# A decoder layer's last stage: its tail of eight groups is spread over ScalarE, GpSimd and VectorE

## The chip, the cores and the metric

The kernel runs on one core of a Trainium2 chip. The metric is the device time of one execution in microseconds. A core has five engines that matter here, each with a queue of its own that it works off in order: TensorE (PE in the rows) for matmuls, VectorE (DVE), ScalarE (ACT), GpSimd (POOL) and SyncE (SP), which here only starts DMA transfers. Engines wait for one another on semaphores, which are counted up by the instruction that has finished.

## What is computed

One decoder layer over 64 sequences of 64 tokens with 128 features, so 4096 tokens: delta-rule attention, a gated mixture of small projections, and a transformer block whose feed-forward part picks two of eight experts for each token. Each of the three parts is added to its input and normalised. Only the end of the last part matters here:

```python
def moe_ff(x, w_gate, w1, b1, w2, b2):
    t = x.reshape(B * T, D)
    probs = jax.nn.softmax(t @ w_gate, axis=-1)
    tw, ti = lax.top_k(probs, TOP_K)
    tw = tw / jnp.sum(tw, axis=-1, keepdims=True)
    out = jnp.zeros_like(t)
    for e in range(N_EXPERTS):
        we = jnp.sum(jnp.where(ti == e, tw, 0.0), axis=-1)
        h = jax.nn.gelu(t @ w1[e] + b1[e]) @ w2[e] + b2[e]
        out = out + we[:, None] * h
...
h = x + attention(layer_norm(x, ln1_w, ln1_b), w_qkv, b_qkv, w_o, b_o)
return h + moe_ff(layer_norm(h, ln2_w, ln2_b), w_gate, w1, b1, w2, b2)
...
x = _layernorm(x + _L0_ffn_ref(x, ...), axis=-1)   # (x - mean) / sqrt(var + 1e-5)
```

So the end of the kernel is, for each token, out = layernorm(r + s0 * m0 + s1 * m1). r is the token's row so far (both residual sums are in it), m0 and m1 are the rows that its two experts gave, s0 and s1 their shares.

## The kernel before

The last stage, `moe_stage`, sorts tokens by expert and works on 39 blocks of 256 rows. TensorE multiplies, ScalarE applies the gelu, VectorE adds the second bias, and GpSimd scatters the rows with indirect DMAs to `mixed_scr` in DRAM, where the two rows of a token lie side by side. Behind the last scatter comes the **tail**, which is what the change touches. It runs over G = 8 groups of GT = 512 tokens, each as TILES = 4 tiles of 128 tokens (on the partitions) by 128 features:

- SyncE loads both expert rows of a group into `mixed[g % TL]`, with TL = 4 buffers (L1997). The load of group g, from g = 4 on, first waits until group g - 4 is combined. All eight loads stand in SyncE's queue ahead of the eight stores of `fin[g % 2]` (L2000), of which each waits for its group's normalising.
- VectorE sums each group in two passes of four instructions, one per tile (L2198): acc = m0 * s0 + r, then acc = m1 * s1 + acc. `acc` has two buffers. r is in `w["x1"]`, which holds the residual sum of all groups.
- VectorE takes mean and variance of each tile, in `LayerNorm.moments` (L819, L824, L827).
- GpSimd raises variance + eps to the power -0.5 (`LayerNorm.root`, L833), 128x4 numbers at once.
- VectorE normalises, in four instructions (`LayerNorm.normalise`, L840), one group behind: `finish(g - 1)` is written after the moments of group g. From g = 2 on it waits for the store that last read the same `fin` buffer.

The order of all of it is the order in which it is written, engine by engine; no scheduler moves anything. ScalarE and TensorE have no part in the tail. `begun`, `combined` and `o_ready` are semaphores that earlier stages have counted up to SPENT = 8, hence the sums in the waits. `mi_added`, `mi_biased` and `mi_x1_ready` are their names in the lists of instructions below, in this order; `kq_in0` and `kq_in1` are `stored`, and `kq_stored0` to `kq_stored3` are `mixed_in`.

Of the kernel before, what the change touches and what calls it, by code (L numbers as in the profile page):

```python
# [31 lines left out]
ALU = mybir.AluOpType  # L32
ACT = mybir.ActivationFunctionType
AX = mybir.AxisListType

P = 128
B, S, D = 64, 64, 128
# [4 lines left out]
G = NTOK // GT  # L42
GB = GT // S
TILES = GT // P
# [51 lines left out]
def decoder_layer(nc, a, out):  # L96
    with ExitStack() as whole:
# [62 lines left out]
        w["dealt"] = [sem("dealt0"), sem("dealt1")]  # L160
        attend_stage(nc, a, w, scr, sem)
        moe_stage(nc, a, w, scr, out, sem)


# [680 lines left out]
def group_tiles(t, g):  # L845

    return t[:, bass.ds(g * TILES, TILES), :]
# [1066 lines left out]
def moe_stage(nc, a, w, scr, out, sem):  # L1914
# [3 lines left out]
    TL = 4  # L1918
# [3 lines left out]
    SPENT = G  # L1922
    y_out = [sem(f"mo_y_out{i}") for i in range(YR)]
    x_in, mixed_in, stored = w["stored"], w["stored"], w["kq_in"]
    rows_from, stored_from = 32, 16 * 2 * HD * NCH // 2
# [4 lines left out]
    def mixed_landed(g):  # L1930
        loads = (NB - 1 - g % TL) // XR + 1
        return rows_from + 16 * loads + 16 * (g // TL + 1)

    cols = w["cols"]
    with ExitStack() as ctx:  # L1935
        def mem(name, shape, n=2, dt=F32):
            return [ctx.enter_context(nc.sbuf_tensor(f"mo_{name}{i}", shape, dt)) for i in range(n)]

        def bank(name, shape, n):
            return [ctx.enter_context(nc.psum_tensor(f"mo_{name}{i}", shape, F32)) for i in range(n)]  # L1940
# [17 lines left out]
        share, = mem("share", [P, 2, G * TILES], 1)  # L1958
# [5 lines left out]
        gel = mem("gel", [P, FC, BS])  # L1964
        y = mem("y", [P, WT, D], YR)
        mixed = mem("mixed", [P, TILES, 2, D], TL)
        acc = mem("acc", [P, TILES, D])
        fin = mem("fin", [P, TILES, D])
        ps_x = bank("ps_x", [P, 512], 2)
        ps_h = bank("ps_h", [P, 512], FC)  # L1970
        ps_y = bank("ps_y", [P, 512], 2)
        ln = LayerNorm(nc, ctx, sem, w, "mo_ln")
# [3 lines left out]
        def used(slot, j):  # L1976

            return 32 * (j // slot + 1)
# [26 lines left out]
        @block.gpsimd  # L2005
        def _(pool):
            nc.gpsimd.iota(marks[:], pattern=[[BS, MOST]], base=0, channel_multiplier=0,
                           allow_small_or_imprecise_dtypes=True).then_inc(ruled, 1)
            nc.gpsimd.iota(block_no[:], pattern=[[1, NB]], base=0, channel_multiplier=0,
                           allow_small_or_imprecise_dtypes=True).then_inc(ruled, 1)  # L2010
            nc.gpsimd.memset(below[:], 0.0).then_inc(ruled, 1)
            pool.wait_ge(ruled, SPENT + 3)
            for e in range(1, NE):
                nc.gpsimd.memset(below[:, e, 0:e], 1.0).then_inc(ruled, 1)
            for j in range(NB):
                pool.wait_ge(based, SPENT + j + 1)
                if j >= YR:
                    pool.wait_ge(y_out[j % YR], used(YR, j - YR))
                ids = rows[j % XR][:, :, D:D + 1].rearrange("p n o -> p (n o)")
                nc.gpsimd.tensor_copy(where[j % YR][:], ids).then_inc(indexed, 1)  # L2020
                pool.wait_ge(indexed, SPENT + j + 1)
                for n in range(WT):
                    nc.gpsimd.indirect_dma_start(  # L2023
                        out=scr["mixed_scr"][:, :],
                        out_offset=bass.IndirectOffsetOnAxis(ap=where[j % YR][:, n:n + 1], axis=0),
                        in_=y[j % YR][:, n, :], in_offset=None,
                        bounds_check=2 * NTOK - 1, oob_is_err=False).then_inc(y_out[j % YR], 16)
            for g in range(G):
                ln.root(pool, w["halfpow"], g % 2, g)

        @block.tensor
        def _(pe):
# [44 lines left out]
        @block.scalar  # L2077
        def _(act):
            nc.scalar.activation(ratio[:], w["margin"][:], ACT.Exp).then_inc(exped, 1)
            act.wait_ge(b1_turned, SPENT + 1)  # L2080
            nc.scalar.copy(b1[:], ps_h[0][:, 0:NJ]).then_inc(b1_ready, 1)
            act.wait_ge(b1_ready, SPENT + 1)
            act.wait_ge(planned, SPENT + 1)

            def stage(j, e):
                if j >= 2:
                    act.wait_ge(lifted, SPENT + (j - 1) * FC)
                nc.scalar.activation(wt_lo[j % 2][:], w["w1_lo"][:, bass.ds(e * FC, FC), :], ACT.Identity
                                     ).then_inc(w_low_in, 1)

            expert = act.value_load(plan[0:1, 0, 0:1], min_val=0, max_val=NE - 1)
            stage(0, expert)
            for j in range(NB):
                if j + 1 < NB:
                    following = act.value_load(plan[0:1, 0, j + 1:j + 2], min_val=0, max_val=NE - 1)
                    stage(j + 1, following)
                for c in range(FC):
                    act.wait_ge(lifted, SPENT + j * FC + c + 1)
                    if j >= 2:
                        act.wait_ge(lowered, SPENT + j - 1)  # L2100
                    nc.scalar.activation(gel[j % 2][:, c, :], ps_h[c][:, 0:BS], ACT.Gelu_apprx_tanh,  # L2101
                                         bias=b1[:, bass.ds(expert * FC + c, 1)]).then_inc(gelued, 1)
                expert = following

        @block.vector
        def _(dve):
            def after(k):
# [30 lines left out]
                                           op0=ALU.mult, op1=ALU.add).then_inc(stepped, 1)  # L2138
# [42 lines left out]
                    add_base(j - 2, experts[j - 2])  # L2181
            add_base(NB - 1, experts[NB - 1])

            def finish(g):
                if g >= 2:
                    dve.wait_ge(stored[g % 2], stored_from + 16 * (g // 2))
                ln.normalise(dve, acc[g % 2], fin[g % 2], g % 2, g).then_inc(o_ready, 1)

            for g in range(G):
                j = g % 2  # L2190
                dve.wait_ge(mixed_in[g % TL], mixed_landed(g))
                if g >= 2:
                    dve.wait_ge(o_ready, SPENT + g - 1)
                for c in range(2):
                    for n in range(TILES):
                        t = g * TILES + n
                        inp = w["x1"][:, t, :] if c == 0 else acc[j][:, n, :]
                        last = nc.vector.scalar_tensor_tensor(out=acc[j][:, n, :], in0=mixed[g % TL][:, n, c, :],  # L2198
                                                              scalar=share[:, c, t:t + 1], in1=inp, op0=ALU.mult, op1=ALU.add)
                    last.then_inc(begun if c == 0 else combined, 1)  # L2200
                    dve.wait_ge(begun if c == 0 else combined, SPENT + g + 1)
                ln.moments(dve, acc[j], j, g)
                if g:
                    finish(g - 1)
            finish(G - 1)


# [21 lines left out]
```

## Time and profile before

| | us |
|---|---|
| median of 3 runs | 1139.7 |
| lowest and highest | 1135.99 and 1142.55 |
| the profiled execution, its own time | 1141.05 |
| its span in the profile | 1139.3 |
| of it from the first load of the tail | 1086.77 to the end |

The profile is one execution, traced by the hardware. A row of the timeline gives the start, the time from there to the end of the last instruction that it covers, the engine, the line, the operation, what it writes and reads, and a count; in brackets stands how long the engine had been idle and for whom it waited. "SPq" is the queue of SyncE: its rows are starts of DMA transfers, not their length. A row of grouped instructions gives their count, their busy time in us, the mean of one in ns, and the idle time of the engine before them with what ended it. Names are cut of digits, so x stands for x1.

### The profile page before, as it was taken

The numbers are of one execution on the slowest core, as the hardware profiler recorded it, in microseconds if no ns is written. First come the engines' busy times: TensorE is split into PE (matmuls) and PEld (weight loads), VectorE is DVE, ScalarE is ACT, GpSimd is POOL, SyncE is SP. The second block draws the span as 40 slices with busy tenths as digits, with TensorE's granted clock in tenths as the row PEclk, the third lists the DMA queues.
The fourth block names the chain that finished last, engine by engine and source line by source line (L and its number), as shares of the span: only waits on it lengthen the run. The fifth ranks groups of instructions, "written<-read, shape, count | busy, mean of one in ns | idle before, by whom it ended". The sixth has DMA issues, their size and how long they took to land. (4 is left out here: it accounts for less than half of the span.)

```text
span 1139.3 us, 19825 instructions
## 1 busy us (share of the span) xinstructions
PE 776.0 (68%) x6076; PEld 599.7 (53%) x6076; DVE 815.5 (72%) x2123; ACT 479.3 (42%) x928; POOL 565.6 (50%) x680
## 2 busy tenths in 40 slices
PE   2665246676777759989994487888887308999900
PEld 1324213333346648767773366666666308999900
DVE  0997499999946657888886288898786415555457
ACT  1785045555533235444441264555453006666500
POOL 1302356666644358778775133344445733666621
PEclk9887758878785569999998598898886558999955
DMA  9962947665501073334410500000000112222152
GB/s 160 372 274 81 290 160 205 195 179 150 148 20 38 18 148 75 75 74 97 96 28 9 151 3 1 7 21 19 19 21 21 38 38 72 72 79 73 46 155 66
DMA packets 80888, 108.04 MB, mean 95 GB/s; under 512 B 18401, under 2 KB 47380, under 8 KB 78625
## 3 DMA queue, kind: packets, MB, share of 16 engines
q1 hardware_dynamic: 70496, 79.83, 27.5%
q0 software_dynamic: 6992, 26.92, 6.2%
q8 instruction: 45, 0.74, 0.3%
q10 hardware_dynamic: 3312, 0.21, 0.2%
q14 instruction: 43, 0.34, 0.1%
HBM read 73.60 MB, written 34.24 MB: 95 GB/s over the span
## 5 line engine op out<-in xcount | busy, mean ns | idle before, releaser
L1245 POOL TENSOR_TENSOR xa_hid_lo<-xa_hid,xa_hid_hi 128x512 fp32r<-128x512 f32 x96 | 134.5, 1416 | 51.1 <-ACT xa_hid_hi L1175 50.9
L1175 ACT ACTIVATE xa_hid_hi<-xa_hid 128x512 fp32r<-128x512 f32 x128 | 79.9, 632 | 116.4 <-DVE xa_hid L1212 116.3
L699 POOL TENSOR_TENSOR qs<-state,qrep 128x512 f32<-128x512 f32 x64 | 80.7, 1270 | 66.0 <-PE ps_o L753 36.6
L1212 DVE SCALAR_TENSOR_TENSOR xa_hid<-xa_ps_h,xa_gates 128x512 f32<-128x512 f32 x128 | 85.2, 685 | 35.9 <-PE xa_ps_h L1120 28.6
L2023 POOL DMA_INDIRECT mixed_scr<-mo_y,mo_where x78 | 76.8, 984 | 42.5 <-POOL mo_where L2020 29.5
L764 PE MATMUL ps_g<-wsel,esel 128*16 128x512 f32 x64 | 42.7, 756 | 80.4 <-POOL wsel L707 80.3
L753 PE MATMUL ps_o<-qs,ident 128*128 128x256 f32 x256 | 86.6, 491 | 0.0
L753 PEld LDWEIGHTS ps_o<-qs,ident 128*128 128x128 f32 x256 | 59.6, 248 | 44.3 <-issue 33.4
L649 ACT ACTIVATE state<-ps_state 128x256 f32<-128x256 f32 x128 | 42.2, 381 | 88.4 <-DVE ps_work L723 85.2
L2101 ACT ACTIVATE mo_gel<-mo_ps_h,mo_b 128x256 f32<-128x256 f32 x156 | 61.4, 474 | 39.9 <-PE mo_ps_h L2055 39.7
L2064 PE MATMUL mo_ps_y<-bT,mo_gel 128*128 x624 | 75.9, 275 | 0.4 <-ACT mo_gel L2101 0.4
L2064 PEld LDWEIGHTS mo_ps_y<-bT,mo_gel 128*128 128x128 f32 x624 | 73.0, 192 | 0.6 <-issue 0.6
L1118 PE MATMUL xa_ps_o<-xa_hid_hi,xa_pout 128*128 128x512 f32 x128 | 52.2, 408 | 14.4 <-DVE xa_hid_lo L1217 12.5
L1687 ACT ACTIVATE at_pT<-at_ps_p 128x512 f32<-128x512 f32 x64 | 35.6, 595 | 59.7 <-PE at_ps_p L1545 59.5
L1118 PE MATMUL xa_ps_h<-xa_x_hi,xa_pin 128*128 128x512 f32 x128 | 51.9, 405 | 11.5 <-DVE xa_hid L1212 7.9
L764 PEld LDWEIGHTS ps_g<-wsel,esel 128*16 128x16 f32 x64 | 3.7, 98 | 96.3 <-POOL wsel L707 67.0
L1785 DVE TENSOR_REDUCE at_top<-at_ps_s 128x16 f32<-128x1024 f32 x32 | 38.9, 1216 | 21.6 <-PE at_ps_s L1535 21.5
L833 POOL TENSOR_TENSOR at_ln_rstd<-at_ln_var,halfpow 128x4 f32<-128x4 f32 x8 | 8.3, 1043 | 87.7 <-DVE at_ln_var L827 87.7
L1119 PE MATMUL xa_ps_h<-xa_x_lo,xa_pin 128*128 128x512 f32 x128 | 50.8, 397 | 0.0
L1120 PE MATMUL xa_ps_h<-xa_x_hi,xa_pin 128*128 128x512 f32 x128 | 50.7, 396 | 0.0
L1120 PE MATMUL xa_ps_o<-xa_hid_hi,xa_pout 128*128 128x512 f32 x128 | 50.2, 392 | 0.0
L1119 PE MATMUL xa_ps_o<-xa_hid_lo,xa_pout 128*128 128x512 f32 x128 | 50.2, 392 | 0.0
(280 smaller groups left out, 2334.9 us busy)
## 6 DMA issues: line engine op xcount, KB each, us to landing
slots_scr<-empty_rows POOLq DMA_DIRECT2D x17, 1056.0 KB, 22.9
krep<-k_scr SPq DMA_DIRECT2D x64, 256.0 KB, 4.5
qrep<-q_scr SPq DMA_DIRECT2D x64, 256.0 KB, 7.0
xa_gates<-gate_scr SPq DMA_DIRECT2D x8, 2048.0 KB, 14.2
mo_rows<-slots_scr SPq DMA_DIRECT2D x39, 132.0 KB, 2.2
mo_mixed<-mixed_scr SPq DMA_DIRECT2D x8, 512.0 KB, 4.0
k_scr<-kT SPq DMA_DIRECT2D x8, 256.0 KB, 8.9
q_scr<-qT SPq DMA_DIRECT2D x8, 256.0 KB, 10.6
```

The lines of the kernel that those rows point to most:

```text
L699: nc.gpsimd.tensor_tensor(qs[hc % 2][:, :, t % HC, :], kept[t % 2][:], qrep[c % 2][:, :, t % CH, :], ALU.mult).then_inc(qs_made, 1)
L753: last = nc.tensor.matmul(ps_o[hc % 2][:, 0:HC * B], w["ident"][:], qs[hc % 2][:, i, :, :].rearrange("p t b -> p (t b)"), start=(i == 0), ...
L764: nc.tensor.matmul(ps_g[:], esel[:, e, :, :].rearrange("p b e -> p (b e)"), wsel[e % 2][:], start=(e == 0), stop=(e == XE - 1)).then_inc(g ...
L1118: nc.tensor.matmul(out, w_hi[:, m, :], o_hi, start=start, stop=False)
L1119: nc.tensor.matmul(out, w_hi[:, m, :], o_lo, start=False, stop=False)
L1120: return nc.tensor.matmul(out, w_lo[:, m, :], o_hi, start=False, stop=stop)
L1175: nc.scalar.activation(hid_hi[m % NS][:], hid[m % NB][:], ACT.Identity).then_inc(high, 1)
L1212: nc.vector.scalar_tensor_tensor(out=hid[m % NB][:], in0=ps_h[m % NB][:], scalar=0.0, in1=gates[j][:, m // XC, :], op0=ALU.max, op1=ALU.mu ...
L1245: nc.gpsimd.tensor_tensor(hid_lo[m % NS][:], hid[m % NB][:], hid_hi[m % NS][:].bitcast(F32), ALU.subtract).then_inc(low_pool, 1)
L2023: nc.gpsimd.indirect_dma_start(out=scr["mixed_scr"][:, :], out_offset=bass.IndirectOffsetOnAxis(ap=where[j % YR][:, n:n + 1], axis=0), in_ ...
L2064: last = nc.tensor.matmul(ps_y[j % 2][:, n * P:(n + 1) * P], gel[j % 2][:, c, n * P:(n + 1) * P], w["w2"][:, bass.ds((e * FC + c) * D, D)] ...
L2101: nc.scalar.activation(gel[j % 2][:, c, :], ps_h[c][:, 0:BS], ACT.Gelu_apprx_tanh, bias=b1[:, bass.ds(expert * FC + c, 1)]).then_inc(gelue ...
```

## The change

- ScalarE makes `part` = m0 * s0, four instructions a group, into one of four new buffers.
- GpSimd adds r to `part`, one instruction of 128x512 a group (`begin_sum`). Sums 0 and 1 stand ahead of its loop, and sum g + 2 ahead of the power of group g.
- VectorE makes acc = m1 * s1 + part, the moments as before, and -mean into `minus_mean`.
- GpSimd, behind its power, multiplies -mean and the power into `centre` (128x4).
- ScalarE normalises in four instructions a group: fin = acc * rstd + centre. It scales groups 0, 1 and 2 first, and then normalises group g and scales group g + 3 in turn.

SyncE's queue stays as it is, with its eight loads ahead of its eight stores.

```diff
@@ -1964,8 +1964,12 @@
         gel = mem("gel", [P, FC, BS])
         y = mem("y", [P, WT, D], YR)
         mixed = mem("mixed", [P, TILES, 2, D], TL)
+        part = mem("part", [P, TILES, D], TL)
         acc = mem("acc", [P, TILES, D])
+        minus_mean = mem("minus_mean", [P, TILES, 1])
+        centre = mem("centre", [P, TILES, 1])
         fin = mem("fin", [P, TILES, D])
+        scaled, negated, centred = (sem("mo_" + n) for n in ("scaled", "negated", "centred"))
         ps_x = bank("ps_x", [P, 512], 2)
         ps_h = bank("ps_h", [P, 512], FC)
         ps_y = bank("ps_y", [P, 512], 2)
@@ -2025,8 +2029,21 @@
                         out_offset=bass.IndirectOffsetOnAxis(ap=where[j % YR][:, n:n + 1], axis=0),
                         in_=y[j % YR][:, n, :], in_offset=None,
                         bounds_check=2 * NTOK - 1, oob_is_err=False).then_inc(y_out[j % YR], 16)
+            def begin_sum(g):
+                pool.wait_ge(scaled, g + 1)
+                nc.gpsimd.tensor_tensor(part[g % TL][:], part[g % TL][:], group_tiles(w["x1"], g), ALU.add).then_inc(begun, 1)
+
+            begin_sum(0)
+            begin_sum(1)
             for g in range(G):
+                if g + 2 < G:
+                    begin_sum(g + 2)
                 ln.root(pool, w["halfpow"], g % 2, g)
+                pool.wait_ge(negated, g + 1)
+                pool.wait_ge(ln.rstd_done, g + (1 + ln.before))
+                if g >= 2:
+                    pool.wait_ge(o_ready, SPENT + g - 1)
+                nc.gpsimd.tensor_tensor(centre[g % 2][:], minus_mean[g % 2][:], ln.rstd[g % 2][:], ALU.mult).then_inc(centred, 1)
 
         @block.tensor
         def _(pe):
@@ -2101,6 +2118,33 @@
                     nc.scalar.activation(gel[j % 2][:, c, :], ps_h[c][:, 0:BS], ACT.Gelu_apprx_tanh,
                                          bias=b1[:, bass.ds(expert * FC + c, 1)]).then_inc(gelued, 1)
                 expert = following
+
+            def finish(g):
+                act.wait_ge(centred, g + 1)
+                if g >= 2:
+                    act.wait_ge(stored[g % 2], stored_from + 16 * (g // 2))
+                for n in range(TILES):
+                    last = nc.scalar.activation(fin[g % 2][:, n, :], acc[g % 2][:, n, :], ACT.Identity,
+                                                bias=centre[g % 2][:, n, :], scale=ln.rstd[g % 2][:, n, :])
+                last.then_inc(o_ready, 1)
+
+            act.wait_ge(weighed, SPENT + 3)
+            def scale_first(g):
+                act.wait_ge(mixed_in[g % TL], mixed_landed(g))
+                if g >= TL:
+                    act.wait_ge(combined, SPENT + g - TL + 1)
+                for n in range(TILES):
+                    t = g * TILES + n
+                    last = nc.scalar.activation(part[g % TL][:, n, :], mixed[g % TL][:, n, 0, :], ACT.Identity,
+                                                scale=share[:, 0, t:t + 1])
+                last.then_inc(scaled, 1)
+
+            for g in range(TL - 1):
+                scale_first(g)
+            for g in range(G):
+                finish(g)
+                if g + TL - 1 < G:
+                    scale_first(g + TL - 1)
 
         @block.vector
         def _(dve):
@@ -2181,28 +2225,21 @@
                     add_base(j - 2, experts[j - 2])
             add_base(NB - 1, experts[NB - 1])
 
-            def finish(g):
-                if g >= 2:
-                    dve.wait_ge(stored[g % 2], stored_from + 16 * (g // 2))
-                ln.normalise(dve, acc[g % 2], fin[g % 2], g % 2, g).then_inc(o_ready, 1)
-
             for g in range(G):
                 j = g % 2
                 dve.wait_ge(mixed_in[g % TL], mixed_landed(g))
+                dve.wait_ge(begun, SPENT + g + 1)
                 if g >= 2:
                     dve.wait_ge(o_ready, SPENT + g - 1)
-                for c in range(2):
-                    for n in range(TILES):
-                        t = g * TILES + n
-                        inp = w["x1"][:, t, :] if c == 0 else acc[j][:, n, :]
-                        last = nc.vector.scalar_tensor_tensor(out=acc[j][:, n, :], in0=mixed[g % TL][:, n, c, :],
-                                                              scalar=share[:, c, t:t + 1], in1=inp, op0=ALU.mult, op1=ALU.add)
-                    last.then_inc(begun if c == 0 else combined, 1)
-                    dve.wait_ge(begun if c == 0 else combined, SPENT + g + 1)
+                for n in range(TILES):
+                    t = g * TILES + n
+                    last = nc.vector.scalar_tensor_tensor(out=acc[j][:, n, :], in0=mixed[g % TL][:, n, 1, :],
+                                                          scalar=share[:, 1, t:t + 1], in1=part[g % TL][:, n, :],
+                                                          op0=ALU.mult, op1=ALU.add)
+                last.then_inc(combined, 1)
+                dve.wait_ge(combined, SPENT + g + 1)
                 ln.moments(dve, acc[j], j, g)
-                if g:
-                    finish(g - 1)
-            finish(G - 1)
+                nc.vector.tensor_scalar(minus_mean[j][:], ln.mean[j][:, :, 0:1], -1.0, None, ALU.mult).then_inc(negated, 1)
 
 
 # ---- launch: one core; inputs and outputs as the reference has them ----
```

On GpSimd, behind the last scatter, the kernel before has eight powers and nothing else (halfpow is a tile of -0.5; the wait is for the variance):

```order
L833 TENSOR_TENSOR mo_ln_rstd0<-mo_ln_var0,halfpow 128x4 [waits ln_var_done]
L833 TENSOR_TENSOR mo_ln_rstd1<-mo_ln_var1,halfpow 128x4 [waits ln_var_done]
```

The change has there, from the first sum to the product of group 1:

```order
L2034 TENSOR_TENSOR mo_part0<-mo_part0,x1 128x512 [waits mo_scaled]
L2034 TENSOR_TENSOR mo_part1<-mo_part1,x1 128x512 [waits mo_scaled]
L2034 TENSOR_TENSOR mo_part2<-mo_part2,x1 128x512 [waits mo_scaled]
L833 TENSOR_TENSOR mo_ln_rstd0<-mo_ln_var0,halfpow 128x4 [waits ln_var_done]
L2046 TENSOR_TENSOR mo_centre0<-mo_minus_mean0,mo_ln_rstd0 128x4 [waits ln_rstd_done,mo_negated]
L2034 TENSOR_TENSOR mo_part3<-mo_part3,x1 128x512 [waits mo_scaled]
L833 TENSOR_TENSOR mo_ln_rstd1<-mo_ln_var1,halfpow 128x4 [waits ln_var_done]
L2046 TENSOR_TENSOR mo_centre1<-mo_minus_mean1,mo_ln_rstd1 128x4 [waits ln_rstd_done,mo_negated]
```

Three sums now stand ahead of the first power, and one between each two of the following powers.

On ScalarE the kernel before ends its work of this stage with the gelu of the last block; in the change this is followed by (L2138 is the scaling, L2127 the normalising):

```order
L2138 ACTIVATE mo_part2<-mo_mixed2,mo_share0 128x128 [waits kq_stored2]
L2138 ACTIVATE mo_part2<-mo_mixed2,mo_share0 128x128 x3
L2127 ACTIVATE mo_fin0<-mo_acc0,mo_centre0,mo_ln_rstd0 128x128 [waits mo_centred]
L2127 ACTIVATE mo_fin0<-mo_acc0,mo_centre0,mo_ln_rstd0 128x128 x3
L2138 ACTIVATE mo_part3<-mo_mixed3,mo_share0 128x128 [waits kq_stored3]
L2138 ACTIVATE mo_part3<-mo_mixed3,mo_share0 128x128 x3
L2127 ACTIVATE mo_fin1<-mo_acc1,mo_centre1,mo_ln_rstd1 128x128 [waits mo_centred]
L2127 ACTIVATE mo_fin1<-mo_acc1,mo_centre1,mo_ln_rstd1 128x128 x3
```

The scaling of group 3 stands behind the normalising of group 0, and so on for the groups that follow.

On VectorE, a group in the middle before:

```order
L2198 SCALAR_TENSOR_TENSOR mo_acc0<-mo_mixed2,mo_share0,x1 128x128 [waits mi_x1_ready,kq_stored2]
L2198 SCALAR_TENSOR_TENSOR mo_acc0<-mo_mixed2,mo_share0,x1 128x128 x3
L2198 SCALAR_TENSOR_TENSOR mo_acc0<-mo_mixed2,mo_share0,mo_acc0 128x128 [waits mi_added]
L2198 SCALAR_TENSOR_TENSOR mo_acc0<-mo_mixed2,mo_share0,mo_acc0 128x128 x3
L819 BN_STATS mo_ln_stats0<-mo_acc0 128x6 [waits mi_biased]
```

and now:

```order
L2236 SCALAR_TENSOR_TENSOR mo_acc0<-mo_mixed2,mo_share0,mo_part2 128x128 [waits mi_x1_ready,mi_added,kq_stored2]
L2236 SCALAR_TENSOR_TENSOR mo_acc0<-mo_mixed2,mo_share0,mo_part2 128x128 x3
L819 BN_STATS mo_ln_stats0<-mo_acc0 128x6 [waits mi_biased]
L819 BN_STATS mo_ln_stats0<-mo_acc0 128x6 x3
L795 MEMSET idle_dve 128x1 [waits ln_stats_done]
L824 BN_AGGR mo_ln_mean0<-mo_ln_stats0 128x2 x4
L827 TENSOR_SCALAR mo_ln_var0<-mo_ln_mean0 128x4 [waits ln_mean_done]
L2242 TENSOR_SCALAR mo_minus_mean0<-mo_ln_mean0 128x4
```

One pass of four has gone; its wait for the normalising two groups back (mi_x1_ready) has stayed, and one for GpSimd's sum (mi_added) stands beside it.

## Rows read from the trace of the kernel before

**Rows 1.** Busy us in the tail: PE, PEld, DVE, ACT, POOL; PEclk, DMA share, GB/s.

```profile
1086.00:1139.30 53.30, 0.00 (x0) 0.00 (x0) 37.84 (x176) 0.00 (x0) 8.33 (x8) 0.50 0.41 118
```

**Rows 2.** Timeline of the tail (start us, us, engine, line, operation, count).

```profile
1090.77 1.14 DVE L2198 SCALAR_TENSOR_TENSOR mo_acc<-mo_mixed,mo_share,x 128x128 f32<-128x128 f32 x4 [10.37 <-DMA mo_mixed<-mixed_scr]
...
1099.48 1.14 DVE L2198 SCALAR_TENSOR_TENSOR mo_acc<-mo_mixed,mo_share,x 128x128 f32<-128x128 f32 x4
1100.65 1.14 DVE L2198 SCALAR_TENSOR_TENSOR mo_acc<-mo_mixed,mo_share,mo_acc 128x128 f32<-128x128 f32 x4
...
1103.15 0.17 DVE L827 TENSOR_SCALAR mo_ln_var<-mo_ln_mean 128x4 f32<-128x4 f32 x1
1103.23 1.11 DVE L840 TENSOR_SCALAR mo_fin<-mo_acc,mo_ln_mean,mo_ln_rstd 128x128 f32<-128x128 f32 x4
1103.40 1.03 POOL L833 TENSOR_TENSOR mo_ln_rstd<-mo_ln_var,halfpow 128x4 f32<-128x4 f32 x1 [3.93 <-DVE mo_ln_var L827]
1104.44 1.14 DVE L2198 SCALAR_TENSOR_TENSOR mo_acc<-mo_mixed,mo_share,x 128x128 f32<-128x128 f32 x4
1105.62 1.14 DVE L2198 SCALAR_TENSOR_TENSOR mo_acc<-mo_mixed,mo_share,mo_acc 128x128 f32<-128x128 f32 x4
...
1107.19 27.05 SPq L2000 DMA_DIRECT2D out_dram<-mo_fin  x8
...
1111.51 1.11 DVE L840 TENSOR_SCALAR mo_fin<-mo_acc,mo_ln_mean,mo_ln_rstd 128x128 f32<-128x128 f32 x4 [3.23 <-DMA out_dram<-mo_fin]
...
1132.72 1.11 DVE L840 TENSOR_SCALAR mo_fin<-mo_acc,mo_ln_mean,mo_ln_rstd 128x128 f32<-128x128 f32 x4 [0.20 <-POOL mo_ln_rstd L833]
```

**Rows 3.** Waits in the tail (who for whom: us in total, times, longest).

```profile
POOL mo_ln_rstd L833 <- DVE mo_ln_var L827: 39.1, 8, 9.5
...
DVE mo_fin L840 <- DMA out_dram<-mo_fin: 3.2, 1, 3.2
```

**Rows 4.** GpSimd's groups by form over the whole kernel (busy us, mean ns, idle).

```profile
L1245 POOL TENSOR_TENSOR xa_hid_lo<-xa_hid,xa_hid_hi 128x512 fp32r<-128x512 f32 x96 | 134.5, 1416 | 51.1 <-ACT xa_hid_hi L1175 50.9
...
L1395 POOL TENSOR_TENSOR x<-at_h,x 128x512 f32<-128x512 f32 x8 | 10.1, 1263 | 0.0
...
L833 POOL TENSOR_TENSOR mo_ln_rstd<-mo_ln_var,halfpow 128x4 f32<-128x4 f32 x8 | 8.3, 1041 | 39.1 <-DVE mo_ln_var L827 39.1
...
L1435 POOL TENSOR_TENSOR at_slot_f<-at_slot 128x8 f32<-128x8 f32 x8 | 1.6, 202 | 0.6
```

**Rows 5.** Timeline of ScalarE in two earlier stages, instructions back to back.

```profile
75.34 0.80 ACT L373 ACTIVATE conv<-ps_p,cols,taps 128x512 f32<-128x512 f32 x1
76.00 0.63 ACT L364 ACTIVATE xT<-ps_t 128x512 f32<-128x512 f32 x1
76.48 1.20 ACT L379 ACTIVATE bT<-ps_p,cols 128x512 f32 x1
...
79.98 0.69 ACT L371 ACTIVATE pad<-ps_p,cols 128x512 f32<-128x512 f32 x1 [1.87 <-DVE vT L393]
80.56 0.77 ACT L373 ACTIVATE conv<-ps_p,cols,taps 128x512 f32<-128x512 f32 x1
...
97.61 0.28 ACT L472 ACTIVATE sc_norm<-sc_ps_n 128x128 f32<-128x128 f32 x1 [0.77 <-PE sc_ps_n L487]
97.79 0.63 ACT L464 ACTIVATE sc_sq<-kT 128x512 f32 x1
98.32 0.61 ACT L465 ACTIVATE sc_sq<-qT 128x512 f32 x1
```

**Rows 6.** The tail's loads (L1997) and stores (L2000): us from issue to landing.

```profile
L1997 SPq DMA_DIRECT2D mo_mixed<-mixed_scr x8: 359/367/507, 1086.8 to 1106.8; - x8
...
DMA to landing us min/median/max: 3.7/4.0/7.0
...
DMA to landing us min/median/max: 2.3/2.3/4.5
```

**Rows 7.** A two-input VectorE operation beside GpSimd's (min/median/max ns).

```profile
L1217 DVE TENSOR_TENSOR xa_hid_lo<-xa_hid,xa_hid_hi x32: 679/1296/1771, 418.5 to 609.5; 128x512 fp32r<-128x512 f32 x32
```

## The prediction, made before the changed kernel had run

> **What bounds the kernel now.** I read the stretches first. The edit touches only the code behind the last matmul, and from 1086 us to the end TensorE and ScalarE do nothing, VectorE is busy 37.8 of 53.3 us and GpSimd 8.3 [rows 1]. Ahead of 1086.77 us every instruction stays as it is, so I cost the tail alone. The timeline of the tail shows its turn: one group of 512 tokens every 4.96 us (1099.48 to 1104.44), nearly all of it VectorE work: 1.14 + 1.14 us for two sums of four tiles, 1.53 us from the end of the second sum (1101.79) to the variance (1103.32), and 1.1 us for the normalising of the group before [rows 2]. The list of waits says the same from the other side: GpSimd waits 39.1 us for VectorE, and VectorE waits once for 3.2 us for a store [rows 3]. That store is the first one, and it is late for a reason that the change keeps: SP's queue holds all eight loads ahead of all stores, and the last load waits for the combined sum of group 3 (1106.76), so store 0 goes out at 1107.19 and has landed at 1111.5 [rows 2].
>
> **What moves.** Of VectorE's 4.96 us a group, one sum (1.14 plus its gap) and the normalising (1.1) leave, and one 128x4 operation of about 0.17 comes, like the one at 1103.15. VectorE alone would need about 1.17 + 1.53 + 0.2 = 2.9 us a group. The moved work goes to ScalarE (four scalings, later four normalisings) and GpSimd (a 128x512 sum and a 128x4 product besides its power). What matters is not the work but the order it stands in. On GpSimd the sum of group g+2 stands ahead of the power of group g. On ScalarE the scaling of group g+3 stands behind the normalising of group g. Put together they close a **ring**: centre(g) on GpSimd, then normalise(g) and scale(g+3) on ScalarE, then sum(g+3) on GpSimd, which stands ahead of power(g+1) and centre(g+1). No buffer breaks it, four partial sums or not: both queues are in order. The ring runs from centre(0) to centre(5), five turns, since groups 6 and 7 have no sum ahead of their power.
>
> **One turn of the ring, term by term.**
> - GpSimd: the sum is a 128x512 add of SBUF tiles, 1.26 us in the nearest row; the power 1.04; the product of 128x4 by a tile 0.20 (the 128x8 product), with 0.07 us of idle time after an earlier result of its own [rows 4]. With 0.05 of gap behind the sum: 1.26 + 0.05 + 1.04 + 0.07 + 0.20 = 2.62.
> - ScalarE has no row for an SBUF tile of 128x128 with a scale from a tile, so I build its pitch (start to start) from rows. A 128x128 from PSUM is followed 0.18 us later by the next (97.61 to 97.79). A source in SBUF adds 0.04: 512 columns have a pitch of 0.53 from SBUF (97.79 to 98.32) against 0.48 from PSUM (76.00 to 76.48). A bias from a tile adds 0.10 (79.98 to 80.56, 0.58), a scale besides it 0.08 (75.34 to 76.00, 0.66) [rows 5]. That is 0.32 for a scaling, 0.40 for a normalising; four each give 1.28 and 1.60, plus 0.1 by which the last one outlasts its pitch (0.69 us long against 0.58).
> - Two hops between the engines, 0.08 each (1103.32 to 1103.40) [rows 2], say 0.2.
> - Sum: 2.62 + 1.28 + 1.60 + 0.1 + 0.2 = **5.8 us** a turn, against 4.96 before. The other loop, normalise(g), combine(g+2), variance, power, centre, normalise(g+2), is 1.7 + 1.2 + 1.53 + 1.1 + 0.3 + 0.2 = 6.0 for two groups, and not the bound; nor is VectorE's 2.9.
>
> Bounds for the unknown ScalarE terms: from below, operands that cost nothing at this size, pitch 0.22 for both kinds, turn 4.7. From above, every instruction takes its whole length with no overlap (0.28 + 0.04 + 0.09 = 0.41 and about 0.49), and the sum on GpSimd takes 1.42, the mean of its rows beside a busy VectorE [rows 4]: turn about 6.4. I take 5.8, since the pitch comes from rows of one engine back to back, and the 0.18 from the very shape. Of the 128-element ScalarE copy the Trainium skill ("VectorE: DVE Perf Modes", section "The TRN2 errata — SBUF-src ops pay a fixed extra latency per instruction") says that it measures 350 cycles at 1.2 GHz, exposed between instructions; an estimate by that page is 0.29 us an instruction of either kind, a turn of 5.2 us and an end some 4 us earlier than mine, still within 0.5% of before. The trace has no such instruction to hold against it.
>
> **The start.** Load 0 lands at 1090.77, as before. Before, VectorE began then; now scale(0) takes 1.4 (to 1092.2), sum(0) runs to 1093.5, and combine(0) starts at 1093.6. It meets sum(1) on GpSimd: a two-input VectorE operation on SBUF took 0.68 alone but 1.30 in the median beside such a sum [rows 7]. I give combine(0) 1.8 for 1.14, so 1095.4. Three sums stand ahead of the first power; the third ends at about 1096.5 if its load has landed by 1093.7 (the loads of the tail landed 3.7 to 7.0 us after issue [rows 6]), hidden behind the variance at 1096.9. Power and product follow: centre(0) at **1098.35**. Later combines start right behind a normalising, 1.28 us ahead of the next sum, and so pass in front of it.
>
> **The sum to the end.** centre(1) = 1098.35 + 5.8 = 1104.15. normalise(1) ends 1105.95. combine(3) waits for it (its target is the tile that group 1 used), ends 1107.2; by the same 0.43 as before, store 0 goes out at 1107.63 and lands 4.3 later, 1111.95. normalise(2) waits for that, where the ring would have let it start at 1110.05: the stall of 3.2 becomes one of 1.9. Then 5.7 to centre(3) at 1117.65, and two turns to centre(5) at 1129.25. normalise(5) ends 1131.05, combine(7) 1132.3, variance 1133.8, power and centre 1135.25, normalise(7) **1137.05**. Before, the last normalising ended at 1133.83 (1132.72 + 1.11); what follows it, a store and the end, is the same. That is **3.2 us later**: the gain of 2 us a group on VectorE goes whole into the ring. The profiled execution took 1141.05 us for a span of 1139.3, so 1144.3 in its terms; its time was 1.35 above the median of the three runs, 1139.7. Against the median I say **1143 us**.
>
> **Rivals.**
> - *ScalarE is cheap at this size.* The bias and scale tiles add nothing to the pitch of 0.22. Four turns less 1.12 (the second of the five is covered by the store's stall), three normalisings on the path less 0.72, the first scaling less 0.40: 7.0 less, 3.8 us faster than before, 1136. For it: the surcharges were read at 512 columns only. Against: 0.58 and 0.66 repeat at every group there.
> - *ScalarE and GpSimd at their full lengths* (slower). No overlap between small instructions, and sums beside VectorE at 1.42 with up to 1.76 seen. The turn is then 6.4: four turns more 0.6, three normalisings more 0.3, the start 0.3 more: 3.6 more, so 6.8 us slower than before, 1146.5. It decides for a slower kernel by measure from a turn of about 6.2 on.
> - *The change does what it says.* If nothing closed the ring, VectorE would set 2.9 us a group: combine(3) at 1104.3, store 0 landed at 1109.0, combine(4) 1112, combine(7) 1120.8, the last normalising ended 1125.6, so 8.2 us faster, 1131.5. The lookahead of three groups speaks for it; the two queues, each in order, against it.
>
> **Chances.** Forecast 0.65, cheap ScalarE 0.12, full lengths 0.20, open ring 0.03. A measurement of this kernel tells about 0.5% (5.7 us) from no change: below 1134 is faster, above 1145.4 slower. Faster has the open ring and a share of the cheap case, 0.06; slower two thirds of the full lengths and an eighth of the forecast, 0.21; the rest, 0.73, is the same. The range takes in both bounds, 1136 and 1146.5, and some of the 6.5 us that three runs lay apart: 1136 to 1148.5.
>
> **What would show it.** In the new profile: centre products 5.8 us apart from the second on, but for one gap near the first stores; GpSimd's sum waiting for ScalarE's scaling, ScalarE's normalising for GpSimd's product; VectorE busy some 22 us in the tail (37.8 less 9.1 for the sum and 8.9 for the normalising, and 1.4 for the eight new operations) and waiting for ScalarE in the rest; GpSimd near 20 us; first combine at 1093.6. Wrong if the products lie 3 us apart (the ring is open), if the blocks of four on ScalarE take under 1 us or over 1.9, or if combines stretch behind sums in the middle groups.

## The result, and the profile after

| | before | changed |
|---|---|---|
| median, 20 runs each | 1139.01 us | 1142.96 us |
| lowest and highest | 1135.24 and 1143.7 | 1139.79 and 1151.65 |
| ratio, 95% interval | | 1.004, 1.0024 to 1.0056 |
| span of the profiled execution | 1139.3 | 1143.2 |
| start of the first load of the tail | 1086.77 | 1087.49 |
| tail, from there to the end | 52.5 | 55.7 |

The changed kernel is about 4 us slower. Its interval lies above 1, so this is more than noise, but it is less than the 0.5% below which the prediction called two kernels the same. The forecast was 1143 us, with "the same" as the likeliest case. The code ahead of the tail is the same, yet that first load starts between 1081.4 and 1094.5 us in the profiled executions of this study. So traces are compared here by the length of the tail, and only the ratios speak for whole runs.

The stretch from 1086 us to the end of the changed kernel (the columns are those of [rows 1]):

```profile
1086.00:1143.20 57.20, 0.00 (x0) 0.00 (x0) 23.00 (x120) 22.73 (x64) 19.84 (x24) 0.50 0.36 111
```

The 37.84 us of VectorE in [rows 1] have become 23.00, as meant, and three engines now share the work almost evenly. But each is busy for only 35 to 40% of a stretch that has grown. The waits there say why (the form of [rows 3]):

```profile
POOL mo_part L2034 <- ACT mo_part L2138: 24.1, 7, 7.0
ACT mo_fin L2127 <- POOL mo_centre L2046: 18.6, 6, 4.9
DVE mo_acc L2236 <- ACT mo_fin L2127: 17.0, 6, 5.0
...
DVE mo_acc L2236 <- POOL mo_part L2034: 13.2, 1, 13.2
...
ACT mo_fin L2127 <- DMA out_dram<-mo_fin: 4.9, 1, 4.9
```

In [rows 3] the only long waits were GpSimd's, which cost nothing, and the 3.2 us for the first store. Now GpSimd waits for ScalarE, ScalarE for GpSimd, and VectorE for ScalarE: two engines that wait for each other, which is the ring. One turn of it in the timeline, from the product of group 0 to that of group 1, with the variance of group 1 on VectorE beside it (the form of [rows 2]):

```profile
1100.42 0.20 POOL L2046 TENSOR_TENSOR mo_centre<-mo_minus_mean,mo_ln_rstd 128x4 f32<-128x4 f32 x1
1100.66 1.65 ACT L2127 ACTIVATE mo_fin<-mo_acc,mo_centre,mo_ln_rstd 128x128 f32<-128x128 f32 x4 [4.89 <-POOL mo_centre L2046]
...
1101.52 0.17 DVE L827 TENSOR_SCALAR mo_ln_var<-mo_ln_mean 128x4 f32<-128x4 f32 x1
...
1102.21 1.26 ACT L2138 ACTIVATE mo_part<-mo_mixed,mo_share 128x128 f32<-128x128 f32 x4
...
1103.55 1.26 POOL L2034 TENSOR_TENSOR mo_part<-mo_part,x 128x512 f32<-128x512 f32 x1 [2.93 <-ACT mo_part L2138]
...
1104.77 1.02 POOL L833 TENSOR_TENSOR mo_ln_rstd<-mo_ln_var,halfpow 128x4 f32<-128x4 f32 x1
...
1105.93 0.20 POOL L2046 TENSOR_TENSOR mo_centre<-mo_minus_mean,mo_ln_rstd 128x4 f32<-128x4 f32 x1
```

Each row but that of VectorE begins where the one ahead of it ends, within 0.15 us. The turn takes 5.51 us, the next 5.50 and the last 5.49 (1124.96 to 1130.45); a group of the kernel before took 4.96 [rows 2]. The variance of group 1 had been there since 1101.69, over 3 us before its power at 1104.77. The power waited for nothing of its own, only for the sum ahead of it in GpSimd's queue.

The start and the one stall, in the same timeline:

```profile
1091.54 1.28 ACT L2138 ACTIVATE mo_part<-mo_mixed,mo_share 128x128 f32<-128x128 f32 x4 [13.94 <-DMA mo_mixed<-mixed_scr]
1092.90 1.26 POOL L2034 TENSOR_TENSOR mo_part<-mo_part,x 128x512 f32<-128x512 f32 x1 [7.00 <-ACT mo_part L2138]
...
1094.29 3.23 DVE L2236 SCALAR_TENSOR_TENSOR mo_acc<-mo_mixed,mo_share,mo_part 128x128 f32<-128x128 f32 x4 [13.17 <-POOL mo_part L2034]
1094.34 2.77 POOL L2034 TENSOR_TENSOR mo_part<-mo_part,x 128x512 f32<-128x512 f32 x2 [0.17 <-ACT mo_part L2138]
...
1099.12 1.15 POOL L833 TENSOR_TENSOR mo_ln_rstd<-mo_ln_var,halfpow 128x4 f32<-128x4 f32 x1 [2.02 <-DVE mo_ln_var L827]
...
1109.52 29.11 SPq L2004 DMA_DIRECT2D out_dram<-mo_fin  x8
...
1111.43 0.20 POOL L2046 TENSOR_TENSOR mo_centre<-mo_minus_mean,mo_ln_rstd 128x4 f32<-128x4 f32 x1
1113.91 1.65 ACT L2127 ACTIVATE mo_fin<-mo_acc,mo_centre,mo_ln_rstd 128x128 f32<-128x128 f32 x4 [4.93 <-DMA out_dram<-mo_fin]
```

The first combine starts 6.8 us after the first load and takes 3.23 us beside sums 1 and 2, where four such instructions take 1.14 alone. The first store still goes out behind the last load, 22.0 us after the first load (20.4 in [rows 2]), and the normalising of group 2 waits for it until 1113.91, some 2.2 us longer than for its own product.

### The profile page after: what moved, and what is told of

It reads as the page before. It is cut to its first block and busy times, and to the rows that moved or that the text cites. A ratio compares the mean times of both kernels' runs of the same rounds, so it can differ in the third digit from the quotient of the medians.

```text
span 1143.2 us, 19864 instructions
## 1 busy us (share of the span) xinstructions
PE 772.9 (68%) x6076; PEld 598.5 (52%) x6076; DVE 800.0 (70%) x2067; ACT 501.6 (44%) x992; POOL 577.2 (50%) x696
## 5 line engine op out<-in xcount | busy, mean ns | idle before, releaser
L699 POOL TENSOR_TENSOR qs<-state,qrep 128x512 f32<-128x512 f32 x64 | 80.7, 1271 | 66.0 <-PE ps_o L753 38.7
L764 PE MATMUL ps_g<-wsel,esel 128*16 128x512 f32 x64 | 42.5, 754 | 82.5 <-POOL wsel L707 82.5
L2027 POOL DMA_INDIRECT mixed_scr<-mo_y,mo_where x78 | 76.8, 984 | 42.5 <-POOL mo_where L2024 29.5
L753 PE MATMUL ps_o<-qs,ident 128*128 128x256 f32 x256 | 84.2, 480 | 0.0
L2118 ACT ACTIVATE mo_gel<-mo_ps_h,mo_b 128x256 f32<-128x256 f32 x156 | 61.5, 473 | 39.6 <-PE mo_ps_h L2072 39.4
## 6 DMA issues: line engine op xcount, KB each, us to landing
k_scr<-kT SPq DMA_DIRECT2D x8, 256.0 KB, 10.6
```

Source lines behind the costliest of these rows:

```text
L699: nc.gpsimd.tensor_tensor(qs[hc % 2][:, :, t % HC, :], kept[t % 2][:], qrep[c % 2][:, :, t % CH, :], ALU.mult).then_inc(qs_made, 1)
L753: last = nc.tensor.matmul(ps_o[hc % 2][:, 0:HC * B], w["ident"][:], qs[hc % 2][:, i, :, :].rearrange("p t b -> p (t b)"), start=(i == 0), ...
L764: nc.tensor.matmul(ps_g[:], esel[:, e, :, :].rearrange("p b e -> p (b e)"), wsel[e % 2][:], start=(e == 0), stop=(e == XE - 1)).then_inc(g ...
L2027: nc.gpsimd.indirect_dma_start(out=scr["mixed_scr"][:, :], out_offset=bass.IndirectOffsetOnAxis(ap=where[j % YR][:, n:n + 1], axis=0), in_ ...
```

## Experiments

Two theories stood against each other. **Ring:** the turn of 5.5 us comes from the order on two queues. **Work:** it comes from the operations and hand-overs themselves, or the first store is what spoiled the change.

The tail is read from one profiled execution of each kernel, the ratio from six or more whole runs of each. Where two kernels share a piece of the tail, their traces agree closely: the first product starts 12.93 us after the first load in the changed kernel and 12.94 in stores. Every difference of tails, as a share of 1139 us, lies within the interval of its ratio.

| kernel | tail, us | ratio to before | 95% interval |
|---|---|---|---|
| before | 52.5 | 1 | |
| changed | 55.7 | 1.004 | 1.0024 to 1.0056 |
| pool_order | 44.1 | 0.9944 | 0.9924 to 0.9963 |
| act_order | 45.1 | 0.9934 | 0.9914 to 0.9954 |
| half_sum | 51.4 | 0.9992 | 0.9973 to 1.0012 |
| apart | 54.2 | 1.0031 | 1.0012 to 1.0049 |
| stores | 53.5 | 1.0001 | 0.9979 to 1.0023 |
| before_stores | 49.1 | 0.9975 | 0.9954 to 0.9996 |
| norm_only | 47.7 | 0.9974 | 0.9953 to 0.9994 |
| norm_stores | 42.5 | 0.9908 | 0.9883 to 0.9934 |
| pool_stores | 39.4 | 0.9877 | 0.9849 to 0.9904 |
| pool_stores_apart | 38.7 | 0.9878 | 0.986 to 0.9897 |

### The ring cut on GpSimd

```diff
             for g in range(G):
-                if g + 2 < G:
-                    begin_sum(g + 2)
                 ln.root(pool, w["halfpow"], g % 2, g)
...
                 nc.gpsimd.tensor_tensor(centre[g % 2][:], minus_mean[g % 2][:], ln.rstd[g % 2][:], ALU.mult).then_inc(centred, 1)
+                if g + 2 < G:
+                    begin_sum(g + 2)
```

> Only the order on GpSimd changes: sum(g+2) stands behind the product of group g, not ahead of its power. Ring theory: no power waits any longer for a sum whose scaling stands behind a normalising. The groups then follow one another every 3.0 us (two groups per loop of normalise, combine, variance, power, product of about 6.0), the first store becomes the only long stall (normalise(2) waits about 4.9 us for it), the last normalising ends near 1126 instead of 1138.2, span 1131, about 8 us under the kernel before. Rival (the turn of 5.5 is set by ScalarE's and GpSimd's work or by the waits of VectorE for the normalising two groups back, not by the order): turn stays over 5 us, span 1141 to 1144.

The tail is 44.1 us, 11.6 less than the changed kernel's, with every operation still there. The products now lie 2.7 to 3.2 us apart, but for 7.9 us at the first store, and VectorE's wait for ScalarE has gone from 17.0 us to 6.1, most of that at the first store:

```profile
1096.12 0.20 POOL L2044 TENSOR_TENSOR mo_centre<-mo_minus_mean,mo_ln_rstd 128x4 f32<-128x4 f32 x1
...
1098.80 0.27 POOL L2044 TENSOR_TENSOR mo_centre<-mo_minus_mean,mo_ln_rstd 128x4 f32<-128x4 f32 x1
...
1102.03 0.20 POOL L2044 TENSOR_TENSOR mo_centre<-mo_minus_mean,mo_ln_rstd 128x4 f32<-128x4 f32 x1
...
1104.78 0.20 POOL L2044 TENSOR_TENSOR mo_centre<-mo_minus_mean,mo_ln_rstd 128x4 f32<-128x4 f32 x1
...
1106.97 1.65 ACT L2127 ACTIVATE mo_fin<-mo_acc,mo_centre,mo_ln_rstd 128x128 f32<-128x128 f32 x4 [5.06 <-DMA out_dram<-mo_fin]
```

So the operations and hand-overs don't set the turn, and that half of the work theory falls with this run. The expected 43.5 us of tail (span 1131 from a start at 1087.5) was 0.6 short.

### The ring cut on ScalarE

```diff
             for g in range(G):
-                finish(g)
                 if g + TL - 1 < G:
                     scale_first(g + TL - 1)
+                finish(g)
```

> Only the order on ScalarE changes: scale(g+3) stands ahead of normalise(g). Ring theory: this cuts the same ring at another place, so it must give nearly the same gain; product(0) stays at about 1100.4 since three sums still stand ahead of the first power, then 3 us a group but for the first store; span about 1133, between 1131 and 1135. Rival (order of GpSimd alone matters, or the turn is set by the work): no gain, span 1141 to 1144. Second rival: the normalising now stands behind a scaling that waits for a load (3.9 us from issue), which closes a new loop: turn 4 us or more, span over 1137.

The tail is 45.1 us, where 45.5 follows from the expected 1133. The first products, with the sum that stood ahead of the next power in the changed kernel:

```profile
1095.42 0.20 POOL L2046 TENSOR_TENSOR mo_centre<-mo_minus_mean,mo_ln_rstd 128x4 f32<-128x4 f32 x1
1095.57 1.26 POOL L2034 TENSOR_TENSOR mo_part<-mo_part,x 128x512 f32<-128x512 f32 x1
...
1098.10 0.27 POOL L2046 TENSOR_TENSOR mo_centre<-mo_minus_mean,mo_ln_rstd 128x4 f32<-128x4 f32 x1
...
1101.33 0.20 POOL L2046 TENSOR_TENSOR mo_centre<-mo_minus_mean,mo_ln_rstd 128x4 f32<-128x4 f32 x1
```

The sum still stands ahead of the power, but it no longer waits. A cut at quite another place gives nearly the same, and the intervals of the two ratios overlap. So neither queue is at fault alone; what costs is that the two orders close a loop. Its first product comes 13.1 us after the first load against 12.0 in pool_order, since three sums still stand ahead of it: that is most of the 1.0 us between the two tails.

### One term of the ring halved

```diff
-  nc.gpsimd.tensor_tensor(part[g % TL][:], part[g % TL][:], group_tiles(w["x1"], g), ALU.add)
+  nc.gpsimd.tensor_tensor(part[g % TL][:, 0:2, :], part[g % TL][:, 0:2, :],
+                          w["x1"][:, g * TILES:g * TILES + 2, :], ALU.add)
```

> GpSimd's sum covers two of the four tiles of each group (the residual row is left out for the other half of the tokens), so it takes 0.64 us for 1.26. Ring theory: the turn goes from 5.50 to 4.87, and the start gets about 1.7 us shorter (first sum shorter, the first combine meets less of the others): span about 1139, 4.2 less than the changed kernel. Rival (the sum is not in the loop): the turn stays 5.5 and only the start gains, 1141.5.

This kernel leaves out the residual row for half of the tokens, so its output is not that of the reference. It serves to measure time.

```profile
1099.12 0.72 POOL L2034 TENSOR_TENSOR mo_part<-mo_part,x 128x256 f32<-128x256 f32 x1 [2.93 <-ACT mo_part L2138]
...
1100.96 0.20 POOL L2046 TENSOR_TENSOR mo_centre<-mo_minus_mean,mo_ln_rstd 128x4 f32<-128x4 f32 x1
...
1105.92 0.20 POOL L2046 TENSOR_TENSOR mo_centre<-mo_minus_mean,mo_ln_rstd 128x4 f32<-128x4 f32 x1
```

The sum takes 0.72 us (not the 0.64 expected), 0.54 less, and the turn 4.96, 0.54 less. The sum is in the ring with its whole length. The tail is 51.4 us, 4.3 less: 2.1 us came from an earlier first product (10.8 us after the first load for 12.9), and 2.2 from the four turns that the stall at the first store doesn't cover.

### Sums 1 and 2 kept off the first combine

```diff
             def begin_sum(g):
                 pool.wait_ge(scaled, g + 1)
+                if g in (1, 2):
+                    pool.wait_ge(combined, SPENT + 1)
```

> Sums 1 and 2 on GpSimd wait until combine(0) on VectorE has ended. Contention theory: combine(0), which took 3.23 us for its four instructions beside these two sums, takes 1.14 again; sum 1 starts 1.1 us later and the product of group 0 comes about 0.9 us earlier than at 1100.42; span 0.9 less, 1142.3. Rival (the first combine is slow because three loads are landing in SBUF at that time, or for being the first): it stays near 3.2, and the product of group 0 comes 2 us later.

```profile
1096.41 1.14 DVE L2238 SCALAR_TENSOR_TENSOR mo_acc<-mo_mixed,mo_share,mo_part 128x128 f32<-128x128 f32 x4 [13.20 <-POOL mo_part L2036]
1097.58 0.87 DVE L819 BATCH_NORM_STATS2 mo_ln_stats<-mo_acc 128x6 f32<-128x128 f32 x4
1097.69 2.50 POOL L2036 TENSOR_TENSOR mo_part<-mo_part,x 128x512 f32<-128x512 f32 x2 [1.40 <-DVE mo_acc L2238]
...
1098.98 1.24 DVE L2244 TENSOR_SCALAR mo_minus_mean<-mo_ln_mean 128x4 f32<-128x4 f32 x1
```

combine(0) is back at 1.14 us, with the same loads landing at that time. The product of group 0 comes at 11.8 us after the first load, 1.2 earlier (0.9 expected), and the tail is 1.5 shorter; the ratios can't tell it from the changed kernel. The last row is a find: a VectorE operation on 128x4 numbers took 1.24 us for 0.16. It began just behind the start of sum 2 (1098.91) and ended with it (1100.22 and 1100.19).

### Stores put among the loads

In the changed kernel and, apart from it, in the kernel before (`store` holds the wait and the transfer that stood in the loop):

```diff
             for g in range(G):
                 if g >= TL:
                     sp.wait_ge(combined, SPENT + g - TL + 1)
...
                 sp.dma_start(mixed[g % TL][:].rearrange("p n c d -> p n (c d)"), src).then_inc(mixed_in[g % TL], 16)
+                if g > TL:
+                    store(g - TL - 1)
-            for g in range(G):
...
+            for g in range(G - TL - 1, G):
+                store(g)
```

> The changed kernel with SyncE's queue reordered: store 0 stands behind load 5, store 1 behind load 6, store 2 behind load 7. The profile of the changed kernel has normalise(2) on ScalarE waiting for store 0 for 4.9 us, of which the ring would have taken 2.7 anyhow. Theory: only the 2.25 us by which the store is later than the ring are won (normalise(2) at 1113.91 could have started at 1111.66), so the tail from its first load to the end goes from 55.7 to 53.5 us, and the turn stays 5.50 in all groups. Rival (the stall was what the new tail lost, without it the split pays): 4 us or more less.

> The kernel before with the same reordering of SyncE's queue and nothing else. VectorE waited 3.2 us once for the first store; it should wait no more: the tail from first load to the end goes from 52.5 to 49.3 us. Rival (stores among the loads slow the loads, or the wait moves to the next store): less than 1.5 us won.

Tails of 53.5 and 49.1 us: 2.2 and 3.4 less than without, as expected within 0.2. No normalising waits for a store any longer; in the changed kernel the turn stays (5.8 us once, 5.5 otherwise):

```profile
1104.41 0.20 POOL L2051 TENSOR_TENSOR mo_centre<-mo_minus_mean,mo_ln_rstd 128x4 f32<-128x4 f32 x1
...
1109.91 0.20 POOL L2051 TENSOR_TENSOR mo_centre<-mo_minus_mean,mo_ln_rstd 128x4 f32<-128x4 f32 x1
```

So the store did not spoil the change. With the reordered queue in both, the change still costs 4.4 us of tail.

### Only the normalising moved

This is the kernel before with `finish` on ScalarE as in the change, and GpSimd's product; both sums stay on VectorE.

> One part of the change alone, on the kernel before: normalising on ScalarE with GpSimd's product, both sums stay on VectorE. No sum on GpSimd and no scaling on ScalarE, so no ring and no meeting on SBUF. VectorE sets 4.1 us a group (two passes of 1.17, 1.53, 0.2); combined(3) ends 18.5 us after the first load's issue, the first store lands at 23.3, normalise(2) waits for it, and combine(4) starts at 25.0 (a stall of 4.7); the tail is 49.2 us against 52.5 before. Rival (hand-over through three engines costs as much as VectorE saves): 52 us or more.

The tail is 47.7 us, 1.5 better than expected: VectorE goes from one group to the next in 3.81 us, not 4.1. From the end of its second pass to the next group's start it takes 1.50 us, where 1.73 had been put: the two short operations at the end of the moments start 0.07 and 0.08 us after one another and overlap what follows. The ratio, 0.9974, is the first below 1 for a part of the change. The store costs more here: when it had landed, the products of groups 2 and 3 were both ready, and ScalarE normalised both groups at once:

```profile
1107.47 3.18 ACT L2118 ACTIVATE mo_fin<-mo_acc,mo_centre,mo_ln_rstd 128x128 f32<-128x128 f32 x8 [7.66 <-DMA out_dram<-mo_fin]
1109.21 1.14 DVE L2210 SCALAR_TENSOR_TENSOR mo_acc<-mo_mixed,mo_share,x 128x128 f32<-128x128 f32 x4 [4.95 <-ACT mo_fin L2118]
```

### Both repairs, and what each part is then worth

pool_stores has the order of pool_order and the stores among the loads.

> Both repairs: sums behind the product on GpSimd, and stores among the loads on SyncE. pool_order had a tail of 44.1 us with a wait of 5.1 us of normalise(2) for store 0, 4.7 behind its product. Theory: these 4.7 go, groups follow at 2.9 us throughout, tail 39.4 us, about 12 us under the kernel before. Rival (loads or the meeting of combines and sums take over): tail over 42 us.

norm_stores has norm_only's parts and the same queue.

> The kernel before with the normalising on ScalarE (as in norm_only) and the stores among the loads. VectorE sets the pace at 3.81 us a group, the 4.95 us that its first pass of group 4 waited for a normalising go: tail 42.7 us against 47.7 of norm_only and 39.4 of pool_stores. It says what GpSimd's sum and ScalarE's scaling are worth in the end: theory some 3 us, since with them ScalarE and the loop over two groups set 2.9 us a group but the start is 2.6 us and more later. Rival (the split of the sum is worth its full 1.17 us a group, over 8 us): tail over 47 us.

The tail of pool_stores is 39.4 us, to the tenth what was expected, and its median 1125.54 us, 1.2% under the kernel before (0.9849 to 0.9904). Its waits have no long row left but those for the start of the tail; of the rest the longest are:

```profile
ACT mo_fin L2132 <- POOL mo_centre L2049: 7.2, 5, 3.9
POOL mo_ln_rstd L833 <- DVE mo_ln_var L827: 5.4, 7, 2.5
DVE mo_acc L2241 <- ACT mo_fin L2132: 1.3, 3, 0.5
```

norm_stores has 42.5 us (42.7 expected). Against before_stores, moving the normalising alone wins 6.6 us of tail; splitting the sum wins 3.1 on top. That is far less than the 1.17 us a group that VectorE saves by it, for two reasons. The first combine starts 3.2 us later than the first sum of norm_stores (7.0 us after the first load for 3.8) and takes 2.25 us, so the first product starts 3.1 us later (12.1 for 9.0). From there the seven steps to the last product take 20.5 us for 26.5, which is 0.87 us each and not 1.17, as VectorE no longer sets the pace alone.

### The last meeting taken out

This is pool_stores with one more wait in `begin_sum`:

```diff
+                if g == 1:
+                    pool.wait_ge(combined, SPENT + 1)
```

> pool_stores, and GpSimd's sum 1 waits until combine(0) on VectorE has ended, so that the two don't meet. Contention theory: combine(0) takes 1.14 us, not 2.25, the product of group 0 comes 1.1 us earlier and nothing behind it is later: tail 38.3 us against 39.4. Rival (what the combine wins the later sum 1 loses): 39.4 us or more.

combine(0) takes 1.14 us, the tail is 38.7 us for 39.4: 0.7 won, not 1.1. The product of group 0 is 1.2 us earlier; the seven steps from it to the last product take 20.9 us for 20.5. 1125.32 us and 1125.54 us of whole runs can't be told apart.

## Why the prediction was right, and the term that missed

- **What bounds the kernel, and where the gain goes.** Right. VectorE's busy time fell by 14.8 us, and the tail grew. Cutting the ring in either place gave 10.6 to 11.6 us back, so the ring is shown, not argued. The signs that the prediction named were there: VectorE busy 23.0 us (22 forecast), GpSimd 19.8 (20), the first combine 6.8 us after the first load (6.8), and blocks of 1.26 and 1.65 us on ScalarE (1 to 1.9).
- **"No buffer breaks it."** This holds only while both orders stay as they are. In the code ScalarE scales TL - 1 groups ahead, so a fifth buffer would put the scaling of group 3 ahead of the normalising of group 0. That is the very order of ScalarE in act_order, whose tail is 10.6 us shorter. A kernel with five buffers was not run.
- **A turn of 5.8 us.** It is 5.5. All of the difference is small terms: the scaling with its overshoot 1.26 (1.38 in the sum), the normalising's pitch 1.55 (1.60), both hops 0.12 (0.2), no gap between sum and power (0.05; the power starts 0.04 before the sum's end), the gap ahead of the product 0.14 (0.07). The pitch built from rows of other shapes was 0.32 and 0.40; the blocks of four say (1.28 - 0.388) / 3 = 0.30 and (1.65 - 0.481) / 3 = 0.39:

```profile
L2127 ACT ACTIVATE mo_fin<-mo_acc,mo_centre,mo_ln_rstd 128x128 f32<-128x128 f32 x32 | 13.1, 481 | 23.6 <-POOL mo_centre L2046 18.6 <-DMA out_dram<-mo_fin 4.9
...
L2138 ACT ACTIVATE mo_part<-mo_mixed,mo_share 128x128 f32<-128x128 f32 x32 | 10.1, 388 | 14.3 <-DMA mo_mixed<-mixed_scr 14.3
```

  The cheap rival (0.22 for both) falls by these two rows. The row read as "the 128x8 product" in [rows 4] is an add in the code (L1435); its 0.20 us was right for the product too. The terms of the upper bound add up to 6.6 us a turn, not to the 6.4 given. The estimate of 0.29 from the Trainium skill ("VectorE: DVE Perf Modes", section "The TRN2 errata — SBUF-src ops pay a fixed extra latency per instruction") agrees with the pitch of the scaling, not with that of the normalising, 0.39, which has a second operand from a tile.
- **The start: this step was wrong in size.** The end of the first product was forecast 11.6 us after the first load and came after 13.1. The term that missed is combine(0), put at 1.8 us and measured at 3.23; the power beside combine(1) added 0.1 (1.15 for 1.04). I had read [rows 7] as a stretch of the one operation that meets a sum. In these traces a VectorE instruction with two SBUF inputs that starts beside a sum ends only behind it. In pool_order, where one sum meets combine(0), one of the four took 1.46 us and the others 0.34 to 0.35:

```profile
L2236 DVE SCALAR_TENSOR_TENSOR mo_acc<-mo_mixed,mo_share,mo_part x32: 339/346/1458, 1091.0 to 1118.2; 128x128 f32<-128x128 f32 x32
```

  Two sums back to back stop combine(0) twice. The Trainium skill ("SBUF — State Buffer", section "SBUF: two separate sides") says of the port pair that VectorE and GpSimd share that it is an exclusive lock for a whole instruction, not a division of bandwidth. Here the traces agree, with 0.34 alone and up to 1.46 beside a sum.
- **Later combines pass ahead of the sums.** Right: the other 28 instructions of the changed kernel took 0.344 to 0.352 us.
- **The first store.** Right in its mechanism: combine(3) to store 0 took 0.44 us (1109.08 to 1109.52), and the stall behind the product was 2.2 us (1.9 in the sum), longer since the turn is shorter.
- **The sum.** A last normalising 3.2 us later than before was forecast; counted from the first load it is 3.7 later (50.74 against 47.06). The two errors, 1.55 late at the start and 0.9 early over three turns, largely cancel: 0.5 is left at the last normalising, with the normalisings on the path 0.1 shorter each. The turn behind the stall was no shorter than forecast, as the product of group 3 sat idle for 0.43 us where the others sat 0.14; why is open. What follows the last normalising is 0.5 us shorter (4.97 for 5.47), where the prediction had put it as the same, so the tail is 3.2 longer. All ten profiled kernels that normalise on ScalarE have 4.9 to 5.1 there, and before_stores has 5.5; why was not tried. The medians of whole runs lie 3.95 us apart, and that of the kernel before is 0.7 under the 1139.7 that the forecast started from. So the agreement of 1143 with 1142.96 is in good part luck.
- **The open-ring rival.** It was priced at 8.2 us faster than before. In pool_order, where the ring is open, the last normalising ends 8.0 us earlier from the first load on, and the tail is 8.4 us shorter. Its mechanism and price were right, and the queues decided that it was not this kernel's case.

## What to carry to other kernels

When a stage is split over engines, write down for each in-order queue what stands ahead of what, and follow one item round: a prefetch that stands ahead of the critical step on one engine, and behind the critical step's consumer on another, closes a loop. Buffers alone don't open it while the two orders stay; a scaling that runs one group further ahead does, as act_order shows. Put work that has slack behind the work that has none, on each queue; one moved line was worth 11.6 us of tail here. Before the second engine is called in, look at what else sits in a queue out of order: stores behind waiting loads cost 3.4 us in the kernel before, 2.2 in the changed kernel, 4.7 in its repaired form and 5.2 with only the normalising moved.

## What the runs showed of the hardware that was not expected

GpSimd's 128x512 sum holds off some VectorE instructions to its end and leaves others alone. Held were the multiply-add of two SBUF tiles (0.34 alone, 1.42 in the changed kernel and 1.46 us in pool_order) and a tensor-scalar of 128x4 numbers (0.16 alone, 1.24 in apart). Four BATCH_NORM_STATS2 that ran inside such a sum took their usual 0.87 us together (1103.61 to 1104.48 in the changed kernel, beside the sum from 1103.55 on). The sum itself lost little: 1.26 us, 1.42 at most. In the changed kernel a sum meets the moments of five groups for nothing, while such a sum beside the first combine costs it 1.1 us in pool_order.
